# Transformer block on 8 cores: the orders of all five engines written anew up to the end of the attention, score tile by score tile

### Which function is being tuned?

```python
h = ada_norm(x, cond, ln1_g, ln1_b, ada1_w, ada1_b)       # shift, scale = split(cond @ w + b)
q, k, v = h @ wq + bq, h @ wk + bk, h @ wv + bv           # 16 heads of 32
q, k = rotary(q), rotary(k)
attn = softmax(where(mask, q @ k.T / sqrt(32), -inf))     # 512 x 512 for each head
x = x + (attn @ v) @ wo + bo
h = ada_norm(x, cond, ln2_g, ln2_b, ada2_w, ada2_b)
out = x + gelu(h @ ff_w1 + ff_b1) @ ff_w2 + ff_b2         # FF = 2048
```

### What does the change do?

No operation is added or dropped and no buffer moves. The order of the calls is new in `start` and `unit_0` to `unit_3` of all five engines; the borders between these functions shift by a call or so, which has no effect of its own. TensorE's semaphore waits move with the calls. From the diff, TensorE:

```diff
             def start():
                 transpose_start(0)
+                warm(1)
+                conditioned(0, 0)
                 transpose_start(1)
-                conditioned(0, 0)
                 warm(1)
                 transpose_conditioned(0, 0)
+                warm(1)
                 transpose_start(2)
-                warm(1)
                 transpose_start(3)
...
-                project(0, 0, 0, 0, range(0, 1))
-                project(0, 0, 1, 0, range(0, 1))
-                project(0, 0, 0, 0, range(1, 2))
-                project(0, 0, 1, 0, range(1, 2))
+                project(0, 0, 0, 0, range(0, 2))
+                project(0, 0, 1, 0, range(0, 2))
                 project(0, 0, 0, 0, range(2, 4))
                 project(0, 0, 1, 0, range(2, 4))
                 pe.wait_ge(raw_done, 1)
                 project(0, 0, 2, 0, range(0, 1))
-                values(0, 0, 0, 0, range(0, 1))
-                project(0, 0, 2, 0, range(1, 4))
-                values(0, 0, 0, 0, range(1, 2))
+                values(0, 0, 2, 0, range(0, 1))
+                project(0, 0, 2, 0, range(1, 3))
+                pe.wait_ge(raw_done, 2)
+                project(0, 0, 3, 0, range(0, 2))
+                project(0, 0, 2, 0, range(3, 4))
+                values(0, 0, 2, 0, range(1, 2))
+                values(0, 0, 0, 0, range(0, 2))
+                project(0, 0, 3, 0, range(2, 4))
                 gather(0, 0)
-                pe.wait_ge(raw_done, 2)
-                project(0, 0, 3, 0, range(0, 3))
                 values(0, 0, 0, 0, range(2, 3))
-                project(0, 0, 3, 0, range(3, 4))
-                values(0, 0, 0, 0, range(3, 4))
                 gather(1, 0)
                 gather(0, 1)
+                values(0, 0, 0, 0, range(3, 4))
                 values(0, 0, 1, 0, range(0, 1))
+                first_scores(0, 0, 0, 1)
                 gather(1, 1)
-                first_scores(0, 0, 0)
                 values(0, 0, 1, 0, range(1, 2))
-                first_scores(0, 0, 1, 2)
-                values(0, 0, 1, 0, range(2, 4))
-                values(0, 0, 2, 0, range(0, 2))
-                first_scores(0, 0, 3)
+                first_scores(0, 0, 2)
                 pe.wait_ge(raw_done, 3)
                 conditioned(1, 0)
-                first_scores(0, 0, 4)
                 values(0, 0, 2, 0, range(2, 3))
-                conditioned(1, 1)
-                first_scores(0, 0, 5, 6)
+                values(0, 0, 1, 0, range(2, 4))
+                first_scores(0, 0, 3)
                 pe.wait_ge(raw_done, 4)
                 transpose_norm(1, 0)
+                first_scores(0, 0, 4)
+                conditioned(1, 1)
+                first_scores(0, 0, 5)
...
             def unit_0():
-                second_scores(0, 0, 0, (0,))
-                first_scores(0, 0, 19, 20)
-                second_scores(0, 0, 0, (1,))
-                values(1, 1, 1, 0, range(1, 4))
+                second_scores(0, 0, 0, (0, 1))
+                values(1, 1, 0, 0, range(2, 3))
+                first_scores(0, 0, 19)
+                values(1, 1, 0, 0, range(3, 4))
                 second_scores(0, 0, 0, (2,))
-                first_scores(0, 0, 21, 22)
+                values(1, 1, 1, 0, range(3, 4))
+                first_scores(0, 0, 20, 21)
```

VectorE (ScalarE's and GpSimd's lists change in the same way):

```diff
             def start():
+                norm_stats(0, 0)
+                norm_stats(0, 1)
+                normed(0, 0)
                 nc.vector.memset(cond[:], 0.0).then_inc(cond_set, 1)
                 dve.wait_ge(vecs_in, 16)
...
-                norm_stats(0, 0)
-                norm_stats(0, 1)
-                normed(0, 0)
...
                 rotate(0, 2)
+                rotate(0, 3)
                 maxima(0, 0, 0, 1)
+                hi_qk(0, 2)
                 normed(1, 0)
-                hi_qk(0, 2)
-                maxima(0, 0, 2)
-                rotate(0, 3)
-                maxima(0, 0, 3, 4, 5, 6, 7, 8)
+                maxima(0, 0, 2, 3, 4, 5, 6, 7)
+                norm_stats(1, 1)
+                maxima(0, 0, 8, 9, 10)
                 hi_qk(0, 3)
-                maxima(0, 0, 9, 10)
+                maxima(0, 0, 11, 12)
```

SyncE:

```diff
             def start():
+                load_first(0)
+                load(ident, 'ident', ident_in)
+                load_ada(0, 0)
                 load(vecs, 'vecs', vecs_in)
-                load(ident, 'ident', ident_in)
+                load_first(2)
                 load(mask8, 'mask', mask_in)
-                load_first(0)
-                load_ada(0, 0)
-                load_first(2)
                 load_half('wq', 0)
                 load_ada(0, 1)
+                load_half('wk', 0)
+                load_ln(1, 0)
                 put_mask()
-                load_half('wk', 0)
...
-                load_weight('wo', slice(0, 512), w_in['wo', 0])
+                stack_start(0, 3)
                 stack_start(0, 2)
                 stack_start(1, 2)
-                stack_start(0, 3)
                 stack_start(1, 3)
+                load_weight('wo', slice(0, 512), w_in['wo', 0])
                 stack_hi(0, 0, 2)
```

More of the change, by code:

```diff
@@ L623, in unit_0 @@
+                project(1, 1, 2, 0, range(3, 4))
                 second_scores(0, 0, 1, (2, 3))
-                first_scores(0, 0, 29)
+                first_scores(0, 0, 26)
+                values(1, 1, 2, 0, range(1, 3))
+                first_scores(0, 0, 27)
+                values(1, 1, 2, 0, range(3, 4))
                 pe.wait_ge(raw_done, 7)
                 project(1, 1, 3, 0, range(0, 1))
-                first_scores(0, 0, 30)
-                project(1, 1, 3, 0, range(1, 4))
-                second_scores(0, 0, 2, (0, 1))
+                first_scores(0, 0, 28)
@@ L630, in unit_0 @@
+                project(1, 1, 3, 0, range(1, 2))
+                second_scores(0, 0, 2, (0,))
+                first_scores(0, 0, 29, 30)
+                project(1, 1, 3, 0, range(2, 4))
+                second_scores(0, 0, 2, (1,))
                 first_scores(0, 0, 31)
-                pe.wait_ge(v_ready, 7)
-                transpose_sum(0, 0, 0)
                 probs_v(0, 0, 0)
@@ L682, in unit_0 @@
                 second_scores(0, 0, 7, (1,))
-                first_scores(1, 1, 16)
                 pe.wait_ge(raw_done, 9)
[L685 to L691, removed]
+                project(2, 0, 1, 1, range(0, 2))
+                first_scores(1, 1, 17, 18)
@@ L692, in unit_0 @@
+                second_scores(0, 0, 7, (2,))
                 pe.wait_ge(max_lo_done, 3)
                 values(2, 0, 0, 1, range(0, 1))
+                project(2, 0, 1, 1, range(2, 3))
+                first_scores(1, 1, 19)
+                project(2, 0, 1, 1, range(3, 4))
+                second_scores(0, 0, 7, (3,))
+                values(2, 0, 0, 1, range(1, 3))
                 first_scores(1, 1, 20)
-                values(2, 0, 0, 1, range(1, 3))
-                first_scores(1, 1, 21)
+                pe.wait_ge(raw_done, 10)
@@ L698, in unit_1 @@
+                values(2, 0, 1, 1, range(0, 1))
             def unit_1():
                 second_scores(1, 1, 0, (0,))
+                values(2, 0, 1, 1, range(1, 2))
+                second_scores(1, 1, 0, (1,))
+                first_scores(1, 1, 21)
+                values(2, 0, 0, 1, range(3, 4))
+                first_scores(1, 1, 22)
                 probs_v(0, 0, 3)
-                first_scores(1, 1, 22)
-                second_scores(1, 1, 0, (1,))
-                first_scores(1, 1, 23)
+                values(2, 0, 1, 1, range(2, 3))
@@ L714, in unit_1 @@
+                second_scores(1, 1, 1, (0, 1))
+                values(2, 0, 1, 1, range(3, 4))
                 first_scores(1, 1, 26)
-                project(2, 0, 2, 1, range(1, 2))
+                project(2, 0, 2, 1, range(1, 3))
                 first_scores(1, 1, 27)
-                project(2, 0, 2, 1, range(2, 3))
-                second_scores(1, 1, 1, (1,))
-                values(2, 0, 1, 1, range(3, 4))
+                project(2, 0, 2, 1, range(3, 4))
+                second_scores(1, 1, 1, (2,))
@@ L728, in unit_1 @@
                 first_scores(1, 1, 31)
[L729 to L734, removed]
+                second_scores(1, 1, 2, (1,))
+                project(2, 0, 3, 1, range(2, 4))
+                values(2, 0, 2, 1, range(1, 2))
+                second_scores(1, 1, 2, (2,))
@@ L735, in unit_1 @@
+                first_scores(2, 0, 0)
+                values(2, 0, 2, 1, range(2, 3))
+                first_scores(2, 0, 1)
                 second_scores(1, 1, 2, (3,))
+                values(2, 0, 2, 1, range(3, 4))
+                first_scores(2, 0, 2)
                 second_scores(1, 1, 3, (0,))
@@ L759, in unit_1 @@
+                project(3, 1, 0, 1, range(2, 3))
+                first_scores(2, 0, 10)
+                project(3, 1, 0, 1, range(3, 4))
+                first_scores(2, 0, 11)
                 second_scores(1, 1, 4, (2, 3))
```

(205 more changed lines are left out.)

567 lines of the change are left out of this document (264 added, 303 removed).

### Where does the old version spend its time?

The page is one execution under the profiler, slowest core; times in us unless marked ns, Lnnn a source line. Parts: engine busy times, 40 slices in busy tenths (PEclk is TensorE's granted clock), DMA queues, the critical chain, the costliest instruction groups (busy, mean ns, idle before and its releaser), DMA issues.

```text
span 410.2 us, 5836 instructions; the slowest of 8 cores (405.6 to 410.2 us)
## 1 busy us (share of the span) xinstructions
PE 390.2 (95%) x1960; PEld 291.2 (71%) x1960; DVE 243.3 (59%) x461; ACT 241.4 (59%) x527; POOL 141.8 (35%) x144
## 2 busy tenths in 40 slices
PE   1989979989999999999999999999999999999996
PEld 1568568645687657676554888888888888888885
DVE  3698978997988888878889574662301311111013
ACT  1355868898999999899976384574442122222220
POOL 3133975563779185830654400030314000000000
PEclk9999989998999999999999999999999999999999
DMA  7997555343251525264634580000000110000002
GB/s 204 304 298 241 146 138 118 82 112 83 62 123 41 141 66 119 50 136 130 185 127 141 194 245 12 0 0 2 1 2 0 42 62 0 0 2 0 0 2 103
DMA packets 21290, 38.08 MB, mean 93 GB/s; under 512 B 3960, under 2 KB 7546, under 8 KB 20428
## 3 DMA queue, kind: packets, MB, share of 16 engines
q1 hardware_dynamic: 18060, 31.41, 28.8%
q10 hardware_dynamic: 3200, 6.29, 4.7%
HBM read 23.50 MB, written 2.17 MB: 63 GB/s over the span
## 4 chain that ended last, share of the span: by engine, by line
PE 84%; DVE 6%; DMA 3%; issue 2%; POOL 1%; SPq 1%; ACT 1%; ACTq 0%; DVEq 0%; POOLq 0%
PE banks L970 21%; PE banks L977 21%; PE banks L380 9%; PE banks L456 7%; PE banks L472 6%; PE banks L487 6%; PE banks L404 5%; PE banks L392 5%; DMA x_res<-in_x 2%; DVE h_b L1586 1%; DVE h_t_lo L1404 1%; DMA q_stack<-q_stack 1%; PE banks L357 1%; PE banks L507 1%; POOL h_t_lo L1932 1%
## 5 line engine op out<-in xcount | busy, mean ns | idle before, releaser
L1474 DVE TENSOR_REDUCE neg_max<-banks 128x1 f32<-128x512 f32 x128 | 83.6, 682 | 17.4 <-PE banks L456 16.5
L1829 DVE TENSOR_TENSOR act_t_lo<-act,act_t_hi 128x512 fp32r<-128x512 f32 x32 | 22.6, 705 | 113.8 <-ACT act_t_hi L1319 113.8
L1065 ACT ACTIVATE banks<-banks,neg_max 128x512 f32<-128x512 f32 x128 | 85.2, 668 | 6.3 <-DVE neg_max L1474 5.8
L1058 ACT ACTIVATE probs<-banks 128x512 f32<-128x512 f32 x128 | 71.1, 601 | 14.4 <-PE banks L472 12.2
L1311 ACT ACTIVATE act<-banks,vecs 128x512 f32<-128x512 f32 x32 | 22.0, 688 | 97.7 <-PE banks L970 93.1
L456 PE MATMUL banks<-k_stack,q_stack 97*128 97x512 f32 x128 | 49.4, 417 | 3.4 <-issue 2.4
L970 PE MATMUL banks<-h_t_hi,w_hi 128*128 128x512 f32 x128 | 50.3, 393 | 0.5 <-POOL h_t_lo L1932 0.5
L970 PE MATMUL banks<-h_t_hi,w_lo 128*128 128x512 f32 x128 | 49.9, 390 | 0.0
L970 PE MATMUL banks<-h_t_lo,w_hi 128*128 128x512 f32 x128 | 49.8, 389 | 0.0
L977 PE MATMUL banks<-w_hi,act_t_lo 128*128 128x512 f32 x128 | 49.8, 389 | 0.0
L977 PE MATMUL banks<-w_hi,act_t_hi 128*128 128x512 f32 x128 | 49.8, 389 | 0.0
(11 more groups left out here) (147 smaller groups left out, 708.5 us busy)
## 6 DMA issues: line engine op xcount, KB each, us to landing
ada<-in_ada_w SPq DMA_DIRECT2D x4, 1024.0 KB, 11.2
w<-in_ff_w ACTq DMA_DIRECT2D x4, 1024.0 KB, 6.8
o<-recip_scratch SPq DMA_DIRECT2D x32, 64.0 KB, 2.1
w<-in_ff_w SPq DMA_DIRECT2D x2, 1024.0 KB, 8.5
out<-x_res SPq DMA_DIRECT2D x8, 256.0 KB, 2.1
q_stack<-part_hi SPq DMA_DIRECT2D x28, 64.0 KB, 2.0
k_stack<-part_hi SPq DMA_DIRECT2D x28, 64.0 KB, 2.0
q_stack<-q_stack SPq DMA_DIRECT2D x7, 256.0 KB, 3.1
```

The source lines that it names most:

```text
L1058: nc.scalar.activation(probs(u, s)[:, hh, :], second_bank(u, i)[0][:], ACT.Exp).then_inc(exp_done, 1)
L1065: nc.scalar.activation(first[i % 3][:], first[i % 3][:], ACT.Exp, bias=neg_max[:, half, i:i + 1], accum_out=sums[:, half, i:i + 1]).then_i ...
L1474: nc.vector.tensor_reduce(neg_max[:, half, i:i + 1], first[i % 3][:], AX_X, ALU.max, negate=True).then_inc(max_done, 1)
L1829: nc.vector.tensor_tensor(act_t[1][:, j % RING, :], act32[:, j % 2, :], f32(act_t[0][:, j % RING, :]), ALU.subtract).then_inc(act_lo_done, 1)
```

### How long did it take before?

| | before |
|---|---|
| time, 3 runs | median 413.52 us, 412.05 to 457.78 |
| profiled execution: span of the slowest core (4) | 410.2 us |
| spans of all cores | 405.6 to 410.2 us |
| granted TensorE clock, mean of a core | 0.992 to 1.000 |
| busy: PE, PEld | 390.2 us (95%), 291.2 us (71%) |
| busy: DVE, ACT, POOL | 243.3, 241.4, 141.8 us |
| chain that ended last | PE 84%, DVE 6%, DMA 3%, issue 2% |

### What happened to the run time?

Change in run time: +1.9%.

| | before | after |
|---|---|---|
| time, median | 413.12 us (4 runs) | 420.52 us (4 runs, 418.5 to 423.4) |
| ratio, 95% interval | | 1.0191, 1.0127 to 1.0254 |
| profiled execution: its own time | | 418.5 us |
| its span, slowest core | 410.2 us (core 4) | 416.7 us (core 6) |
| spans of all cores | 405.6 to 410.2 us | 413.8 to 416.7 us |

The kernel is slower by 1.9%, with nearly the same busy time on every engine. One execution of before that took 457.78 us was disturbed and is left out of the ratio.

The account below looks back on a forecast made before the run. TensorE was taken to bound the kernel, without a gap from about 100 us on. Gains of 1.2 + 1.2 + 0.8 = 3.2 us from 413.5 us gave a forecast of 410.3 us, range 405.5 to 415 us.

Parts of the forecast that it names:

- The stretch from 100 us on: TensorE from about 100 us shows no gap, 20.00 us busy of 20; a new order gains only inside busy time.
- The opening: Before 100 us: x issued first and its statistics first on VectorE, following large loads moved up; 1.2 of 1.3 us gained.
- The holes between 50 and 100 us: TensorE's idle time before and around score products, 4.6 us together; 1.2 us counted as gain, VectorE being 78 to 88% busy.
- The clock: Granted clock 0.96, 0.94, 0.91 behind and around the 50-60 us hole loses 3.4 us; smaller holes give back 0.8 us.
- The way to the other side: Gathers behind fourth projection delay first scores; 2.4 us hole before second scores, clock falls: 418.1 us; slower by over 2%: 0.05.

### Why was the prediction wrong?

The main cause of the 1.9%: in the last unit, three MLP weight loads on ScalarE's DMA queue (768 KB to 1 MB each) were moved into the same microseconds as two chains of small DMAs that TensorE has to wait for. One load goes out within 0.5 us of the last row of maxima (8 KB), which then takes 4.5 to 5.7 us to land instead of 1.8 to 2.4 us and holds the second scores for 1.5 to 2.5 us; from the 97th second score to the last, TensorE takes 29.1 to 29.8 us on the four cores that keep their clock behind this wait and 30.8 to 31.7 us on the four whose clock falls, after 27.8 us. The sums of exponentials are transposed 9.5 us later than before (219.6 after 210.1 us, medians of the cores), so the store and load of their reciprocals fall behind the other two weight loads, and the last output projection stands 2.4 to 3.7 us. From the first up to the first down product (up and down are those of the MLP's first and second weight) TensorE takes 18.3 us after 13.7 us (medians): 2.9 us are the wait, and on the five cores whose clock fell to the lower level behind it another 1.9 us are lost, on the other three 0.3 us. With the one load moved back, the kernel took 1.0104 of the time before; with the sums alone moved back 1.0057; with both 1.0017 (0.9984 to 1.0050), so that these two make the measured loss. Each wait stays when only the other part is undone. The late sums do no harm without the loads: put alone into the kernel before, they gave 1.0021 (0.9988 to 1.0054).

Point by point:

- **The stretch from 100 us on, taken as fixed.** This is the step that failed: the forecast read TensorE as full there and left the stretch out of the sum, as if a new order could only gain. (In the trace before it was nearly full: 19.69 and 19.51 us busy of 20 between 200 and 240 us.) It was full because its operands came in time, with little to spare in the last unit. There the store and load of the reciprocals took 7.7 us in the kernel before (store issued at 215.09 us, the last of four loads at 220.63 us, landing 2.1 us later) and were used at 224.75 us, 2.0 us after that. The store met a weight load there too and took 4.2 us to land; what kept that harmless was the early turn of the sums. With the late turn it is harmless only when the loads have landed before. The forecast never asked which transfers of the last unit change their order against each other. All 6.2 us of the traces' loss arose behind 192 us.
- **The opening, from which 1.2 us were to come.** The first transpose came 1.07 us earlier on the slowest cores (7.72 us after 8.79 us) and 1.8 us earlier in the cores' median, as the forecast had it. But the new list then waits 2.8 us for the conditioning weights ahead of the second transpose, and at the first projection 0.3 us is left (22.1 after 22.4 us); in four experiments that kept this opening and ran on one chip it was 0.9 to 1.0 us, and 2.1 to 2.6 us at the first second score, but with both parts of the last unit undone the time was still no shorter than before. The timeline of after, core 6:

```profile
0.74 0.46 SPq L2223 DMA_DIRECT2D x_res<-in_x  x1
...
7.72 1.08 PE L413 MATMUL banks<-ident,x_ln 128*128 128x128 f32 x4 [7.72 <-DVE x_ln L1601]
...
11.57 2.04 PE L507 MATMUL banks<-ada,ident 128*128 128x512 f32 x2 [2.76 <-DMA ada<-in_ada_w]
```

- **The holes between 50 and 100 us, another 1.2 us.** Between 50 and 100 us TensorE's idle time fell from 4.6 to 3.8 us on the slowest core, but between 40 and 50 us it rose from 0.6 to 1.5 us. The large hole of 2.4 us became several small ones that end with ScalarE or VectorE. From the first to the 97th second score, with which the last unit starts, it took 130.4 us before and 131.7 us after: nothing was gained.
- **The clock, the last 0.8 us.** The slowest core lost 3.4 us to the clock between 50 and 100 us in both kernels, before over three stretches (0.96, 0.94, 0.91), after in one (0.83 over 20 us). No part came back.
- **The way to the other side that was named** (later gathers, later first scores, a hole ahead of the second scores) did not happen: the first score started at 38.7 after 38.3 us, the first second score at 61.1 after 62.1 us. The time was on that side, 420.5 us and so past the range's end of 415 us, through another mechanism.

The Trainium skill, page "DMA: Bandwidth & Descriptors", sections "Queues, rings and completion order" and "Issuing engines are not separate DMA queues", says that transfers of different issuing engines end up on the same 16 DMA engines, which switch between queues a whole packet at a time. The traces agree: a row of 8 KB on SyncE's queue landed in 1.8 to 2.4 us alone and in 4.5 to 5.7 us beside a load on ScalarE's queue. How the engines took turns between the two no run shows.

The Trainium skill, page "TensorE: Matmul & The Clock Gate", section "What's actually happening", says that the slow clock is the default and that activity releases it. The trace agrees as far as it goes: after the stand of 2.4 us the products' distance rose from 0.23 to 0.43 us, and the clock of these 20 us was 0.92. On three other cores, which stood 2.6 to 3.2 us, the clock did not fall.

The time of the change (420.5 us) lies 7.4 us over before, the spans of the traced executions only 6.5 us apart: the trace of the change is of the fastest of its four executions (418.5 us), 2.0 us under their median, that of before of one 1.1 us under its median. Open is why two of the others took 422.1 and 423.4 us: their slowest cores were other ones (0 and 5, 420.3 and 421.6 us, at clocks of 0.992 and 0.984), and no trace of them was taken.

### What carries over to other kernels?

A new order of a full engine moves the transfers that feed it too. Before trusting one, list the small DMAs on the chain (maxima, sums, anything stored and loaded again), and see what large load is issued in the 2 to 3 us around each, on any queue; keep weight loads behind the landing of the small one. A dependency should do that more surely than a place in a list (no run tried it): with the loads at their old places in the new order, the collision came back on two of eight cores, where the load left within 0.3 us of the row, and not on the others, on four of which it left only 0.36 to 0.47 us after it. A small transfer that may meet a load should be begun early: in the kernel before the reciprocals' store went out 9.7 us before their use, met a load and cost nothing.

### What did the runs show of the hardware that was not expected?

The last store of the reciprocals (8 KB) took 1.3 to 2.2 us when no weight load was under way and 3.1 to 5.5 us behind one of 768 KB or 1 MB, over all the kernels; the row of maxima took up to 7.2 us beside 1 MB. Two waits of 1.5 to 3.7 us each, with the lower clock behind most of them, made 1.9% of a kernel of 413 us, though DMA packets took only a third of the engines' span (28.2% and 5.0% for the two queues).
